# A transformer block with two feed-forward halves on one core: the next sequence's norm and first projections placed inside the work on the sequence before it

**Trace summary.** The page is one execution under the profiler, slowest core; times in us unless marked ns, Lnnn a source line. Parts: engine busy times, 40 slices in busy tenths (PEclk is TensorE's granted clock), DMA queues, the critical chain, the costliest instruction groups (busy, mean ns, idle before and its releaser), DMA issues. The chain is left out here.

```text
span 3082.8 us, 58621 instructions
## 1 busy us (share of the span) xinstructions
PE 2770.2 (90%) x19008; PEld 1657.4 (54%) x19136; DVE 2047.0 (66%) x4311; ACT 2006.0 (65%) x5037; POOL 1220.6 (40%) x1228
## 2 busy tenths in 40 slices
PE   6998999899799899988989989998998988999898
PEld 4664444466566444456656544445665654444565
DVE  7776666577676666657667666665767766665675
ACT  4775666577677566667767656666766766665675
POOL 3332555533332355553343235555324314555432
PEclk8999999899899999989999999999999999999899
DMA  3000111000000111000000011100001001110000
GB/s 111 1 1 20 37 36 34 2 1 2 32 1 1 33 36 35 23 2 1 1 33 1 1 36 37 36 19 2 1 1 33 1 1 36 37 36 20 1 1 8
DMA packets 41278, 58.28 MB, mean 19 GB/s; under 512 B 9169, under 2 KB 30289, under 8 KB 40785
## 3 DMA queue, kind: packets, MB, share of 16 engines
q1 hardware_dynamic: 41040, 55.21, 5.8%
HBM read 53.09 MB, written 2.10 MB: 18 GB/s over the span
## 5 line engine op out<-in xcount | busy, mean ns | idle before, releaser
L1022 ACT ACTIVATE aprobs<-psum,acol 128x512 f32<-128x512 f32 (+3 forms) x768 | 405.1, 577 | 387.6 <-PE psum L626 302.8
L313 POOL TENSOR_TENSOR acc<-acc,aprobs 128x512 f32<-128x512 f32 (+3 forms) x512 | 449.6, 900 | 295.4 <-ACT aprobs L1022 295.3
L1379 DVE CUSTOM_DVE_ANT_0 lsq<-psum,arow 128x512 f32<-128x512 f32 (+3 forms) x768 | 397.0, 554 | 239.7 <-PE psum L597 130.9
L273 POOL TENSOR_TENSOR rot<-rot,tsin 128x512 f32<-128x512 f32 x256 | 328.0, 1283 | 567.2 <-DVE tsin L1177 567.2
L914 ACT ACTIVATE psum<-psum,negm 128x128 f32<-128x128 f32 x1024 | 355.6, 360 | 61.4 <-DVE negm L1188 60.5
L282 POOL TENSOR_TENSOR rot<-rot,rn 128x512 f32<-128x512 f32 x256 | 262.1, 1045 | 256.5 <-ACT rn L899 256.1
L621 PE MATMUL psum<-aqq,akk 128*128 128x512 f32 (+3 forms) x768 | 323.7, 422 | 9.9 <-ACT aprobs L1022 5.1
L642 PE MATMUL psum<-aprobs,v 128*64 128x512 f32 (+3 forms) x1536 | 331.8, 510 | 0.0
L444 PE MATMUL psum<-pt,vw 64*128 64x128 f32 x2048 | 281.1, 283 | 22.0 <-ACT pt L919 22.0
L444 PEld LDWEIGHTS psum<-pt,vw 64*128 64x128 f32 x2048 | 244.5, 187 | 65.5 <-issue 40.2
L1188 DVE TENSOR_REDUCE negm<-psum 128x4 f32<-128x512 f32 x256 | 165.0, 686 | 158.6 <-PE psum L411 158.6
(11 more groups left out here) (142 smaller groups left out, 6050.7 us busy)
## 6 DMA issues: line engine op xcount, KB each, us to landing
arow<-a_rows SPq DMA_DIRECT2D x64, 512.0 KB, 4.8
awq<-a_proj SPq DMA_DIRECT2D x64, 64.5 KB, 1.9
xn<-xt SPq DMA_DIRECT2D x5, 512.0 KB, 3.3
tab<-tables SPq DMA_DIRECT2D x2, 1024.0 KB, 8.8
awv<-a_val SPq DMA_DIRECT2D x32, 64.0 KB, 3.8
abv<-a_bv SPq DMA_DIRECT2D x32, 64.0 KB, 3.8
awo<-a_out SPq DMA_DIRECT2D x32, 64.0 KB, 1.8
out<-x SPq DMA_DIRECT2D x4, 512.0 KB, 2.7
```

Source lines behind the costliest of these rows:

```text
L273: nc.gpsimd.tensor_tensor(r, r, tsin[:, i, :], ALU.add).then_inc((addq_done, addk_done)[i], 1)
L313: nc.gpsimd.tensor_tensor(to, to, new, ALU.add).then_inc(acc_done[j], 1)
L1022: fn(aprobs[:, c % 3, j, 0:qn], psum[:, 4 + j, 0:qn], ACT.Exp, bias=acol[:, q, j, kb:kb + 1], scale=D ** -0.5).then_inc(ap_done[j], 1)
L1379: last = nc.vector.tensor_tensor_reduce(junk[:, j, 0:kn], psum[:, bank + j, 0:kn], arow[:, j, k:k + kn], 1.0, -3e38, ALU.add, ALU.max, acc ...
```

**Starting point.**

- time, median of 3: 3093.51 us (3093.16 to 3093.79)
- profiled execution: 3084.65 us, span 3082.8 us
- TensorE busy: 2770.2 us (90%)
- VectorE busy: 2047.0 us (66%)
- ScalarE busy: 2006.0 us (65%)
- GpSimd busy: 1220.6 us (40%)
- mean granted TensorE clock: 0.97

**Task.**

```python
def ffn(x):                          # two layers, each:
    for l in range(2):
        h = shift_token(x)           # the upper 64 features come from the token before
        q, k, v = split(h @ wqkv)    # 8 heads of 64
        q, k = rotary_xpos(l2norm(q) * qs, l2norm(k) * ks)
        x = x + local_attention(q * 8, k, v) @ wo        # window 64, and the one before
        h = layernorm(shift_token(x)) * lg + lb
        a, g = split(h @ w1 + b1)
        x = x + (a * gelu(g)) @ w2 + b2
    return x
x = x + 0.5 * ffn(layernorm(x))
x = x + causal_alibi_attention(layernorm(x))             # 16 heads of 64
x = x + 0.5 * ffn(layernorm(x))
```

**Patch.** The norm of sequence s + 1 is computed behind the attention of sequence s, in waits of the first layer of `ffn(s, 1)`, into `z`; `z` and `zsq` are the buffer `v`, which only attention uses. The head of the next sequence's first layer (rounding, the parts of `hl`, three projections, the rotation of two blocks, one turn) is issued in the last layer of `ffn(s, 1)`. The subtraction for its `hl` is done by GpSimd (`rest_h`) and not by VectorE. GpSimd copies `z` to `y` after three blocks of the first layer and `xn` to `x` after all eight. What precedes the first sequence stands ahead of the loop, and the last pass computes a head for a fifth sequence of zeros that nothing uses. The last `down(1)` of a sequence comes ahead of the next first scores.

```diff
+
+        z = v[:, 0, :, :].rearrange("p n d -> p (n d)")
+        zsq = v[:, 1, :, :].rearrange("p n d -> p (n d)")
 
 
...
-            def ffn(s, ph):
-                for l in range(LAYERS):
-                    layer(s * (2 * LAYERS) + ph * LAYERS + l, l)
+            def rest_h(lay):
+                pool.wait_ge(rk_done, lay * NB)
+                for i in range(3):
+                    t0, t1 = PIECES[i]
+                    h0 = max(t0, 1)
+                    pool.wait_ge(hh_done, lay * 3 + i + 1)
+                    pool.wait_ge(k_done, lay * NB)
+                    if i:
+                        pool.wait_ge(hl_done, lay * 3 + i)
+                    nc.gpsimd.tensor_tensor(hl[0:D, t0:t1], z[0:D, t0:t1], hh[0:D, t0:t1].bitcast(F32), ALU.subtract)
+                    nc.gpsimd.tensor_tensor(hl[D:P, h0:t1], z[D:P, h0 - 1:t1 - 1], hh[D:P, h0:t1].bitcast(F32),
+                                            ALU.subtract).then_inc(hl_done, 1)
+                pool.wait_ge(hl_done, lay * 3 + 3)
+
+            def fresh_y(s):
+                pool.wait_ge(hl_done, s * (2 * LAYERS) * 3 + 3)
+                for b in range(2):
+                    pool.wait_ge(res_done, s * 4)
+                    product(y[:, half(b)], z[:, half(b)], ones[:, :]).then_inc(y_set, 1)
+
+            def fresh_x(s):
+                for b in range(2):
+                    pool.wait_ge(x_in, s * 16 + 16)
+                    pool.wait_ge(x_out, s * 16)
+                    product(x[:, half(b)], xn[:, half(b)], ones[:, :]).then_inc(x_ready, 1)
 
             def attn(s):
                 def pair(it):
@@ -316,14 +342,18 @@
                     pair(s * APAIRS + p)
 
             pool.wait_ge(ones_set, 2)
+            rest_h(0)
             with pool.Fori(0, SEQS) as s:
-                for b in range(2):
-                    pool.wait_ge(x_in, s * 16 + 16)
-                    pool.wait_ge(x_out, s * 16)
-                    product(x[:, half(b)], xn[:, half(b)], ones[:, :]).then_inc(x_ready, 1)
-                ffn(s, 0)
+                layer(s * (2 * LAYERS), range(3))
+                fresh_y(s)
+                layer(s * (2 * LAYERS), range(3, NB))
+                fresh_x(s)
+                layer(s * (2 * LAYERS) + 1)
                 attn(s)
-                ffn(s, 1)
+                for l in range(LAYERS):
+                    layer(s * (2 * LAYERS) + LAYERS + l)
+                rest_h(s * (2 * LAYERS) + 2 * LAYERS)
...
+            def fresh_centre(s):
+                pe.wait_ge(x_in, s * 16 + 32)
+                for b in range(2):
+                    mm(psum[:, 4 + b, :], centre[:, :], xn[:, half(b)], start=True, stop=True).then_inc(cen_done, 1)
 
             def prepared(l):
...
+            def blocks(this, lay, below, later, entry, head=False, fresh=False):
                 (queries_keys, values, turned, scores, turned_probs, weighted, centred, variance, up, down) = this
-                if below is None:
+                if below is None and not head:
                     queries_keys(0)
                     queries_keys(1)
                     turned(0)
+                    fresh_variance()
                     queries_keys(2)
+                    fresh_settled()
                 for c in range(NB + 1):
...
                     later[0](1)
                 up(4)
                 if later is not None:
+                    if fresh:
+                        pe.wait_ge(ymlp_done[0], lay + 1)
                     later[2](0)
-                    later[0](2)
+                    if not fresh:
+                        later[0](2)
                 if entry is not None:
                     entry[1]()
                 up(5)
                 if entry is not None:
                     entry[2](lay)
-                if later is None:
+                if fresh:
+                    later[0](2)
+                if later is None or fresh:
                     down(1)
 
...
+                parts = [layer(lay + l, l, ln + l) for l in range(LAYERS)] + [layer(lay + LAYERS, 0, None)]
                 for l in range(LAYERS):
-                    blocks(parts[l], lay + l, parts[l - 1] if l else None, parts[l + 1] if l + 1 < LAYERS else None,
-                           entry if l + 1 == LAYERS else None)
+                    fresh = ph == 1 and l + 1 == LAYERS
+                    blocks(parts[l], lay + l, parts[l - 1] if l else None, parts[l + 1] if l + 1 < LAYERS or fresh else None,
+                           entry if l + 1 == LAYERS else None, ph == 0, fresh)
 
             def attn(s):
...
+            queries_keys(0)
+            queries_keys(1)
+            turned(0)
+            queries_keys(2)
             with pe.Fori(0, SEQS) as s:
-                layernorm(s * LNS, xn, x_in, (s * 16 + 16,) * 2)
+                def fresh_variance():
+                    for b in range(2):
+                        pe.wait_ge(lsq_done, (s * LNS + 3 + LAYERS) * 2 + b + 1)
+                        mm(psum[:, 6 + b, :], meanw[:, :], zsq[:, half(b)], start=True, stop=True).then_inc(var_done, 1)
+
+                def fresh_settled():
+                    pe.wait_ge(ln_done, (s * LNS + 3 + LAYERS) * 2 + 2)
+
                 at = attn(s)
                 ffn(s, 0, at)
                 at[-1]()
                 layernorm(s * LNS + 2 + LAYERS, x, att_done, [(s + 1) * (2 * APAIRS) + b - 1 for b in range(2)])
+                fresh_centre(s)
                 ffn(s, 1)
 
...
+                def rounded_h(i, of=y):
                     t0, t1 = PIECES[i]
                     h0 = max(t0, 1)
-                    if i != 1:
+                    if of is y and i != 1:
                         act.wait_ge(ymlp_done[i // 2], lay)
-                    fn(hh[0:D, t0:t1], y[0:D, t0:t1], ACT.Copy)
-                    fn(hh[D:P, h0:t1], y[D:P, h0 - 1:t1 - 1], ACT.Copy).then_inc(hh_done, 1)
+                    if of is z:
+                        act.wait_ge(k_done, n0)
+                    fn(hh[0:D, t0:t1], of[0:D, t0:t1], ACT.Copy)
+                    fn(hh[D:P, h0:t1], of[D:P, h0 - 1:t1 - 1], ACT.Copy).then_inc(hh_done, 1)
 
...
+            def blocks(this, first, below, later, entry, fresh=False):
                 (rounded_h, squares, norms, queries, values, weights, turned, centred_squares, deviations, gelu) = this
                 if first:
                     for i in range(3):
                         rounded_h(i)
                     squares(0)
+                    fresh_squares()
                     norms(0)
                     squares(1)
                     queries(0)
+                    fresh_deviations()
                 for c in range(NB + 1):
...
-                    if c == 0 and not first:
+                    if c == 0 and below:
                         rounded_h(2)
+                    if fresh and c in (NB - 2, NB - 1):
+                        for i in ((0, 1), (2,))[c - NB + 2]:
+                            later[0](i, z)
...
-                if later is not None:
+                if later is not None and not fresh:
                     later[0](0)
                     later[0](1)
...
+                lay, ln = s * (2 * LAYERS) + ph * LAYERS, s * LNS + (1 if ph == 0 else 4 + LAYERS)
+                if ph == 1:
+                    act.wait_ge(ln_done, (s * LNS + 3 + LAYERS) * 2)
...
-                           entry if l + 1 == LAYERS else None)
+                    fresh = ph == 1 and l + 1 == LAYERS
+                    blocks(parts[l], ph == 1 and l == 0, l > 0, parts[l + 1] if l + 1 < LAYERS or fresh else None,
+                           entry if l + 1 == LAYERS else None, fresh)
...
+            act.wait_ge(ln_done, 2)
+            rounded_h, squares, norms, queries = layer(0, 0, None)[0:4]
+            for i in range(3):
+                rounded_h(i, z)
+            squares(0)
+            norms(0)
+            squares(1)
+            queries(0)
+            norms(1)
             with act.Fori(0, SEQS) as s:
-                layernorm(s * LNS)
+                def fresh_squares():
+                    ln = s * LNS + 3 + LAYERS
+                    for b in range(2):
+                        act.wait_ge(cen_done, ln * 2 + b + 1)
+                        fn(zsq[:, half(b)], psum[:, 4 + b, :], ACT.Square).then_inc(lsq_done, 1)
+
+                def fresh_deviations():
+                    ln = s * LNS + 3 + LAYERS
+                    for b in range(2):
+                        act.wait_ge(var_done, ln * 2 + b + 1)
+                        act.wait_ge(ln_done, ln * 2)
+                        fn(rstd[:, b, :], psum[:, 6 + b, :], ACT.Ln, bias=eps_b[:, :]).then_inc(vln_done, 1)
+                        act.wait_ge(vln_done, ln * 2 + b + 1)
+                        fn(rstd[:, b, :], rstd[:, b, :], ACT.Exp, scale=-0.5).then_inc(rstd_done, 1)
+
                 at = attn(s)
                 ffn(s, 0, at)
...
+                def rest_h(i, of=y):
                     t0, t1 = PIECES[i]
                     h0 = max(t0, 1)
```

(151 more changed lines are left out.)

**After the run.** Run time went down by 1.3%.

The changed kernel took 3051.11 us (median of 4 runs, 3041.88 to 3060.20) against 3093.34 us before: a ratio of 0.9865, 95% interval 0.9833 to 0.9896, faster by 42 us. Its profiled execution took 3048.2 us.

A forecast was written before the change was run, and what follows sets the result against it. The prediction took TensorE to bound the kernel at 90% of the span, but starved at the sequence seams. Its terms, 65 - 10 - 5 - 4, gave about 46 us less: 3047 us, range 3030 to 3066 us.

The forecast's parts named there:

- Seams, 65 us: At three inner seams between sequences, 24.6 us less through the layer seam's shape, 2.8 back for the down projection: 65 us.
- The moved norm, 10 us: In the first layer behind attention, four times: half of the norm's 5.2 us chain, 2.6 us, on the path.
- The rounding in the last blocks, 1 us per sequence: ScalarE's rounding inside the last blocks may cost another 1 us each, 4 us in the total.
- The end, 5 us: Last sequence: gains nothing, carries a useless head, and its last up projections end 5 us later against the variance.
- GpSimd's subtractions cost nothing: Ahead of the seam GpSimd idles 46.07 us, so its subtractions cost nothing, and VectorE sheds them.
- The way to the slower side: Behind attention, norm waits and GpSimd's copies cost first layers over 16 us per sequence: about 3105 us; slower, chance 0.04.

**Why the prediction was right, and which of its steps missed.**

The forecast was 3047 us, 3030 to 3066; measured were 3051.11 us. The sign, the range and the main cause held: **the three seams between sequences shrank from 120.9 to 58.9 us in sum, because the norm and the first projections, rotation and turn of the next sequence run inside work that is there anyway.** With the norm alone moved, and the head left at the start of its sequence, the seams took 98.6 us and the kernel 3065.85 us; 22.3 us of the 62.0 come with the norm, 39.7 with the head. That the total came within 5 us is partly luck: the traces have 9 us less cost for the moved norm and 3 less at the end than forecast, and 15 more for the rounding and 7 in the first layers, which the sum does not have at all.

- *Seams, 65 us.* The step took a seam between two layers of one sequence (15.6 us) as the model, plus 2.8 us for the down projection that now comes first. Measured: 62.0 us. The model was good: without the loop's jump a seam takes 18.03 us, against the 18.4 us of the sum. What it left out is the jump back. Before, TensorE stood still 0.88 us at the first jump, in this row,

```profile
785.93 1.98 PE L337 MATMUL psum<-xn,centre 128*128 128x512 f32 x4 [0.88 <-issue]
```

  and 3.98 us a little later for the norm's chain; now two waits at the jump, 2.55 and 2.40 us at the first seam, are on the path. That the chain used to hide them is an inference. With the loop over the sequences written out the seams were 4.8 us shorter in sum and the first layers behind them 8.4, 13.2 us in all. The whole kernel took 3042.49 us, 8.6 less, as clock drops in other stages differed. The jump was the largest cost missing from the sum.
- *The moved norm, 10 us: half of its 5.2 us chain on the path, four times.* This step failed: it costs 0.6 us in all. (The chain was also read too short: it starts with the norm's first matmul at 785.93 us, not with the end of the residual at 787.04, and lasts 6.3 us.) From the first norm matmul behind attention to the first scores it took 24.00 us before and 24.23 after in the first sequence (96.35 and 96.95 us in all four). Windows of this stretch (start:end, length, then busy us of TensorE, its weight loads, VectorE, ScalarE and GpSimd, then the granted TensorE clock, the DMA share and GB/s), before:

```profile
568.45:592.45 24.00, 15.51 (x36) 7.91 (x35) 13.06 (x22) 11.22 (x23) 7.60 (x7) 0.64 0.00 1
```

and after, with the timeline of the added variance matmuls and of the wait for `z`:

```profile
570.79:595.02 24.23, 17.36 (x44) 8.67 (x43) 14.25 (x24) 14.65 (x29) 7.65 (x7) 0.79 0.00 0
...
589.02 3.50 PE L877 MATMUL psum<-v,meanw 128*128 128x512 f32 x4
...
593.45 1.28 DVE L1597 TENSOR_TENSOR v<-psum,rstd 128x512 f32<-128x512 f32 x2
...
595.02 0.38 PE L430 MATMUL psum<-fmask,ident 128*128 128x512 bf16 x1 [1.06 <-DVE v L1597]
```

  3.4 us more of ScalarE work and 1.2 of VectorE fit into waits. The granted clock rose from 0.64 to 0.79: later projections of the head ran at 0.40 us (the level of 2.4 GHz) where before they took 0.63 (1.2 GHz), which made room for the added matmuls.
- *The rounding in the last blocks, 1 us per sequence.* Right cause, wrong size, and half of it unseen. ScalarE's six copies cost 2.15 us in each sequence, 8.6 in all: TensorE waits for the copies that come behind them (2.48 us for `pt`, 1.38 before, and 1.51 us for `qt`, where it had waited 0.42). In two of four sequences the granted clock then fell in that layer and cost 5 us more, 9.9 in all. With the copies moved behind the blocks, that layer took 82.04 to 82.06 us with a clock of 1.00 in all four sequences, as before; but the time, 3049.06 us, hardly moved: in its trace the seams took 9.0 us more and the first layers 5.5. Over six traced kernels, this layer lost its clock in 9 of 12 cases with the copies in its blocks and in none of 12 without. The wait does not decide alone: it was as long in the sequences that kept their clock.
- *The end, 5 us.* Measured 2.3 us. The useless head costs 4.3 us against the kernel with the norm alone moved, which has no such head (22.78 and 18.52 us from the last variance on); the kernel before took 20.50, with a granted clock of 0.86 there.
- *GpSimd's subtractions cost nothing.* Nothing in the runs speaks against it: with VectorE doing them the up projection came 0.92 us later at the first seam and the seams were 1.4 us longer in sum. The medians, 3057.11 against 3051.11 us, do not separate the two.
- *The way to the slower side*, that moved norm and GpSimd's copies hold up the first layers by 16 us per sequence, did not happen: the first layers lost 7.2 us in sum, and with the loop written out those behind a seam take 95.25 us (95.6 to 96.4 before). The 3105 us of this way do not quite add up: 65 us gained against 64, 5 and 4 lost give some 3102.

Between the fastest and slowest run the spread grew from 2.7 us (6.0 in seven later executions of the kernel before) to 18.3. It goes with the clock: a mean granted clock of 0.980 went with 3041.88 us, of 0.975 with 3060.20. In which layers the untraced executions lost it is not shown. The Trainium skill, page "TensorE: Matmul & The Clock Gate", section "Loop structure matters more than you think", says: "Whether your matmuls stay warm is determined by **your loop nest**". The traces agree as far as order goes: six copies placed inside the blocks brought drops into that layer, 9 of 12 against none of 12. When exactly one comes they don't show.

**What to carry to other kernels.**

Price a seam by a seam of the same kernel that is already overlapped: here that gave the length to half a microsecond, the loop's jump apart. Then look at what the old wait was hiding, as a loop's jump back can stay unseen until its stretch is dense. Work that is moved into another stage is free or dear by its place in one engine's order: a norm of 3.4 us on ScalarE cost nothing in a latency chain, while 2.9 us of copies ahead of a copy that TensorE waits for cost 2.15 us and clock besides.

**What the runs showed of the hardware.**

- In this kernel the jump back over the long loop body costs idle time that nothing releases: 2.55 + 2.40, 1.32 + 1.89 and 1.08 + 1.86 us on TensorE and, at the first, 3.44 us on ScalarE; none with the loop written out. Behind each jump TensorE's next projections ran at 0.63 us and not 0.40. What the engines do in it was not tried.
- With eight matmuls added to a stretch in which TensorE often waits, the others ran faster: 15.51 us of busy time became 17.36, at a granted clock of 0.79 in place of 0.64, and the stretch grew by 0.23 us only.
- Matmuls that stand dense behind short waits lost their clock in some sequences and not in others with the same waits: with 1.5 and 2.5 us of waiting ahead, the fourth layer took 84.3 us at a granted clock of 1.00 or 87.5 to 89.2 us at 0.94 to 0.96.
